# Attention stage with the second norm and the projection pulled one step ahead in a software pipeline

**Trace summary.** How to read it: one execution, slowest core, us unless ns; L and a number is a source line. 1 busy time by engine, 2 the same in 40 slices (tenths; PEclk the granted TensorE clock), 3 DMA queues, 4 the chain that set the end, 5 groups by cost and what they waited for, 6 DMA issues and landing times. The chain is left out here.

```text
span 1085.3 us, 21615 instructions
## 1 busy us (share of the span) xinstructions
PE 879.5 (81%) x6054; PEld 728.7 (67%) x6054; DVE 795.5 (73%) x2646; ACT 572.5 (53%) x1951; POOL 336.6 (31%) x307
## 2 busy tenths in 40 slices
PE   4999999667999999995589899899899615988800
PEld 3877777556999999995356566666667415877700
DVE  5898998585788888884647988988976854656625
ACT  2433443254434444330399888988888504666600
POOL 0000000003011111102421456645634572777840
PEclk9999999879999999998689999999988956999965
DMA  6465565278333334422221332322211004998879
GB/s 232 153 215 187 192 219 188 88 238 278 101 131 130 124 109 132 137 74 78 82 67 49 103 99 71 92 74 56 80 45 32 22 14 141 188 189 177 146 164 340
DMA packets 108293, 142.13 MB, mean 131 GB/s; under 512 B 17287, under 2 KB 89080, under 8 KB 106024
## 3 DMA queue, kind: packets, MB, share of 16 engines
q1 hardware_dynamic: 83496, 110.81, 32.0%
q0 software_dynamic: 20352, 26.01, 11.9%
q10 hardware_dynamic: 4352, 4.20, 1.1%
HBM read 80.90 MB, written 65.54 MB: 135 GB/s over the span
## 5 line engine op out<-in xcount | busy, mean ns | idle before, releaser
L1616 ACT ACTIVATE h_pr<-h_ps_s,h_mx 128x120 f32<-128x120 f32 x512 | 179.7, 386 | 19.8 <-DVE h_mx L1788 19.0
L1414 POOL DMA_INDIRECT rows_d<-h_row,h_dest x128 | 128.6, 1005 | 141.5 <-DVE h_dest L1932 105.3
L1616 ACT ACTIVATION_READ_ACCUMULATOR h_pr<-h_ps_s,h_mx 128x1 f32 x512 | 119.3, 233 | 0.0
L2059 POOL DMA_INDIRECT sums_d<-m_yo,m_tok x64 | 101.3, 1583 | 44.7 <-ACT m_yo L2142 20.1
L912 POOL DMA_INDIRECT e_xg_all<-xn_d,e_tok_of x40 | 42.0, 1050 | 193.9 <-DVE e_y_all L1246 150.5
L1073 ACT ACTIVATE e_hid_all<-e_ps_f,e_b 128x616 f32<-128x616 f32 x64 | 49.7, 776 | 89.8 <-PE e_ps_f L979 51.1
L1788 DVE TENSOR_REDUCE h_mx<-h_ps_s 128x4 f32<-128x480 f32 x128 | 82.7, 649 | 17.1 <-PE h_ps_s L1478 17.0
L994 PE MATMUL e_ps_y<-e_fc_hi,e_hid_hi 128*128 128x256 f32 (+1 forms) x320 | 92.3, 289 | 0.3 <-DVE e_fc_lo L1207 0.3
L1490 PE MATMUL h_ps_p<-consts,h_pr 128*120 128x128 f32 x512 | 84.3, 290 | 9.2 <-ACT h_pt L1626 8.3
L994 PE MATMUL e_ps_y<-e_fc_lo,e_hid_hi 128*128 128x256 f32 (+1 forms) x320 | 89.3, 279 | 0.0
L994 PE MATMUL e_ps_y<-e_fc_hi,e_hid_lo 128*128 128x256 f32 (+1 forms) x320 | 89.3, 279 | 0.0
(11 more groups left out here) (284 smaller groups left out, 2429.5 us busy)
## 6 DMA issues: line engine op xcount, KB each, us to landing
e_fc<-in_fc_t SPq DMA_DIRECT2D x16, 1024.0 KB, 5.2
rows_d<-a_empty_rows SPq DMA_DIRECT2D x32, 272.0 KB, 2.8
sums_d<-a_zeros SPq DMA_DIRECT2D x34, 256.0 KB, 3.3
m_xr<-rows_d SPq DMA_DIRECT2D x32, 272.0 KB, 3.5
m_part<-sums_d SPq DMA_DIRECT2D x32, 256.0 KB, 6.4
m_w<-in_moe_w SPq DMA_DIRECT2D x32, 192.0 KB, 3.8
y_d<-e_y_all SPq DMA_DIRECT2D x40, 128.0 KB, 1.7
a_x_in<-in_x SPq DMA_DIRECT2D x16, 256.0 KB, 3.2
```

Source lines behind the costliest of these rows:

```text
L1414: pool.indirect_dma_start(rows_d, bass.IndirectOffsetOnAxis(ap=dest[t.n % 3][:, n:n + 1], axis=0), row[t.n % 3][:, n // TOP1, :], None, bo ...
L1616: act.activation(pr[n % 4][:, h, :], ps_s[n % 4][:, h * CTX:(h + 1) * CTX], ACT.Exp, bias=mx[n % 4][:, h:h + 1], accum_out=sums[t.p][:, s, ...
L2059: pool.indirect_dma_start(sums_d[t.p], bass.IndirectOffsetOnAxis(ap=tok[t.q][:, c:c + 1], axis=0), yo[t.q][:, c, :], None, compute_op=ALU. ...
```

**Starting point.**

- median of 3 runs: 1084.97 us (1081.84 to 1091.86)
- the profiled execution: 1087.86 us, span 1085.3 us
- mean granted TensorE clock of the span: 0.911
- PE busy, share of the span: 879.5 us, 81%
- DVE busy: 795.5 us, 73%
- ACT busy: 572.5 us, 53%
- POOL busy: 336.6 us, 31%
- scatter of rows, POOL L1414, x128: 128.6 us busy, 141.5 us idle before them
- exps, ACT L1616, x512: 179.7 us busy, mean 386 ns, 19.8 us idle before them
- turns kept, ACT L1626, x128: 79.8 us busy, mean 624 ns, 15.1 us idle before them
- peaks, DVE L1788, x128: 82.7 us busy, mean 649 ns, 17.1 us idle before them

**Computes.**

```python
def _L1_xattn_ref(query, key_value, Wq, bq, Wk, bk, Wv, bv, Wo, bo):
    Q = query @ Wq.T + bq; K = key_value @ Wk.T + bk; V = key_value @ Wv.T + bv
    ...                                    # 16 heads of 16
    scores = jnp.einsum('bhqd,bhkd->bhqk', Q, K) / np.sqrt(HEAD_DIM)
    scores = jnp.where(causal[None, None], scores, -jnp.inf)
    attn = jax.nn.softmax(scores, axis=-1)
    out = jnp.einsum('bhqk,bhkd->bhqd', attn, V)
    return out.transpose(0, 2, 1, 3).reshape(B, SQ, D_MODEL) @ Wo.T + bo

def _L1_ffn_ref(x, gate_w, bias, W1, W3, W2, sw1, sw3, sw2):      # E = 32, K = 4
    scores = jax.nn.sigmoid((X @ gate_w.T).astype(jnp.float32))
    _, idx = jax.lax.top_k(scores + bias[None, :], K)
    w = jnp.take_along_axis(scores, idx, axis=-1)
    w = w / jnp.clip(jnp.sum(w, axis=-1, keepdims=True), 1e-12, None)
    pos = jnp.take_along_axis(jnp.cumsum(onehot, axis=0) - 1, eid[:, None], axis=1)[:, 0]
    ...                                    # rows go to slot (expert, pos), experts, sum

x = x + _L0_ffn_ref(_layernorm(x), ...)
x = x + _L1_xattn_ref(_layernorm(x), ctx_1024, ...)
x = x + _L1_ffn_ref(_layernorm(x), ...)
```

**Change tried.** In the lists of `phase_heads`:

- VectorE: the residual add, the moments, the variance, the Newton steps and the normalised rows of the second norm move from the step after the attention (places 0.2 to 4.4 of stage 5) into the attention's own step (6.15 to 7.3 of stage 4). Gate scores and routing move from stage 6 to stage 5, the prefix and the slots from the end of step 6 (5.7 to 6.6) to its beginning (0.35 to 0.95). The peaks of groups 5 to 7 are issued earlier (3.3, 4.3, 6), the second half of the mix later (3.45).
- ScalarE: the root of the second norm moves to 7.05 of stage 4, the copy of the turned rows and the gates' exp to the beginning of stage 5 (1.05, 2.05).
- TensorE: inverse sums at 2.3 and the two halves of the projection at 4.1 and 5.2 (they were at 3.3, 5.5 and 7.5); transposes of the normalised rows and gate scores at 0.5 and 1.25 of stage 5 (5.3 and 7.3); the prefix at 0.3 of stage 6 (5.6).
- The waits that keep the shared banks apart follow the new order, and the special places of the last steps are dropped.
- GpSimd's list is unchanged: the scatter of tile s-6 stands in step s at place 1, behind the gather of tile s.

```diff
             def turn_x(t):
                 pe.wait_ge(S["xn_done"], (t.n + 1) * HALVES)
-                wait(pe, S["pf_done"], t.n - 4)
+                wait(pe, S["pf_done"], t.n - 3)
...
             # inverse_sums
                 wait(pe, S["ot_done"], t.n)
-                wait(pe, S["ex_done"], t.n - 1)
+                wait(pe, S["ex_done"], t.n)
...
             def turn_x3(t):
                 pe.wait_ge(S["xn3_done"], (t.n + 1) * HALVES)
-                wait(pe, S["ot_done"], min(t.n + 2, BATCH))
+                pe.wait_ge(S["ot_done"], t.n + 1)
                 wait(pe, S["ex_done"], t.n)
...
             # prefix
                 wait(pe, S["cnt_done"], t.n)
-                wait(pe, S["q_done"], min(t.n + 5, BATCH) * DC)
+                wait(pe, S["q_done"], min(t.n + 4, BATCH) * DC)
...
             unrolled(pe, [[],
                            [],
-                           [(1.3, turn_x), (3.5, queries(0)), (4.4, queries(1)), (4.45, value_bias), (6.3, scores(0))],
+                           [(1.3, turn_x), (3.5, queries(0)), (4.15, queries(1)), (4.16, value_bias), (6.3, scores(0))],
                            [(0.2, scores(2)), (2.1, scores(4)), (4.2, scores(6))] + placed(turn, (1, 2, 3, 4, 5, 6, 7)),
-                           [(0, turn(NG - 1)), (1.2, attend(0)), (2.2, attend(1)), (3.3, inverse_sums), (5.5, project(0)),
-                            (7.5, project(1))],
-                           [(5.3, turn_x3), (7.3, gates)],
-                           [(5.6, prefix)]], BATCH,
-                     last={5.5: 3.7, 7.5: 3.8}, last_from=BATCH + 3)
+                           [(0, turn(NG - 1)), (1.2, attend(0)), (2.2, attend(1)), (2.3, inverse_sums), (4.1, project(0)),
+                            (5.2, project(1))],
+                           [(0.5, turn_x3), (1.25, gates)],
+                           [(0.3, prefix)]], BATCH)
...
                             placed(exps, range(8)) + placed(keep, (1.1, 2.1, 3.1, 4.1, 5.1, 6.1, 7.1)),
-                            [(0.1, keep(NG - 1)), (3.2, attended)],
-                            [(2.3, root3), (6.2, turned_x3)],
-                            [(0.5, gates)]], BATCH)
+                            [(0.1, keep(NG - 1)), (3.05, attended), (7.05, root3)],
+                            [(1.05, turned_x3), (2.05, gates)]], BATCH)
...
             unrolled(ve, [[],
-                           [(1.6, mix(0)), (2.6, mix(1)), (3.6, mix_done), (4.5, first_norm_var), (6.5, first_norm_a),
+                           [(1.6, mix(0)), (3.45, mix(1)), (4.0, mix_done), (4.5, first_norm_var), (6.5, first_norm_a),
                             (6.6, first_norm_b), (6.7, first_norm_c), (7.5, first_normed), (7.6, prepare)],
                            [(7.45, peaks(0))],
-                           placed(lambda n: peaks(n + 1), range(7)) + [(0.6, prepare_bias)],
-                           [(1.1, inverse), (1.2, inverse_spread), (3.4, attended)],
-                           [(0.2, add), (0.3, second_norm), (1.05, second_norm_var), (2.7, second_norm_a), (2.8, second_norm_b),
-                            (3.1, second_norm_c), (4.4, second_normed)],
-                           [(1.3, gates), (1.4, gate_score), (2.2, biased), (2.3, largest), (2.4, places), (2.5, experts),
-                            (3.2, one_hot), (3.3, any_hot), (3.5, count_a), (3.55, count_b), (4.1, own_scores), (4.2, chosen),
-                            (5.1, chosen_sum), (5.2, sum_guard), (5.3, sum_inverse), (5.4, row_tail), (5.7, prefix), (5.8, own_prefix), (6.05, position),
-                            (6.1, past_end), (6.5, past_end_far), (6.6, slot)]], BATCH,
-                     last={1.1: 0.1, 1.2: 0.15, 2.7: 1.45, 2.8: 1.5, 3.1: 1.55, 4.4: 1.6, 3.4: 1.7}, last_from=BATCH + 3)
+                           placed(lambda n: peaks(n + 1), (0, 1, 2, 3, 3.3, 4.3, 6)) + [(0.6, prepare_bias)],
+                           [(1.1, inverse), (1.2, inverse_spread), (3.4, attended), (6.15, add), (6.2, second_norm), (6.4, second_norm_var),
+                            (7.1, second_norm_a), (7.15, second_norm_b), (7.2, second_norm_c), (7.3, second_normed)],
+                           [(2.2, gates), (2.25, gate_score), (2.4, biased), (2.45, largest), (2.5, places), (2.55, experts),
+                            (3.5, one_hot), (3.55, any_hot), (3.6, count_a), (3.65, count_b), (4.1, own_scores), (4.2, chosen),
+                            (5.1, chosen_sum), (5.2, sum_guard), (5.3, sum_inverse), (5.4, row_tail)],
+                           [(0.35, prefix), (0.4, own_prefix), (0.5, position), (0.55, past_end), (0.9, past_end_far), (0.95, slot)]], BATCH)
```

**Forecast.** No engine alone was taken to set the pace, but a ring of three nearly full engines: TensorE, VectorE and ScalarE. Sum: 1085 - 8 + 3 - 9 = 1071 us, range 1057 to 1086.

**After the run.** Change in run time: +2.6%.

The changed kernel takes 1119.36 us (median of 4, 1112.17 to 1122.23) beside 1088.39 us for the one before on the same chip: ratio 1.0264, 95% interval 1.0209 to 1.032. The medians differ by 31.0 us; the ratio puts the loss at about 29 us. The profiled execution has a span of 1120.3 us, 35.0 us more than before, and a mean granted clock of 0.88.

The account below looks back on a forecast made before the run.

Parts of the forecast that it names:

- The clock: TensorE's 2.2 us wait a step before transposes of normalised rows goes, with fewer low-clock stretches: gain of 8 us.
- The new ring: At step's end VectorE waits for ScalarE's root before next peaks; ScalarE idles 1.5 us a step, net cost 3 us.
- The step that failed: Most of ScalarE's new idle time, 22 us in fifteen steps, replaces 27.1 us of its waits for peaks and turns.
- The end: Last three scatters at the stage's end: slots ready a step earlier, saving 7 to 9 us, taken as 9.
- The way to slower: The new wait adds its full 1.5 us every step and the clock falls as before: 1098 us; slower 0.09.

**Why the prediction was wrong.**

The prediction was 1071 us, 1057 to 1086, with faster most likely. The kernel took 1119.36 us, 2.6% more than before. The cause is that the steps of the attention stage became longer, in two ways of about the same size. The new order costs 24.6 us over the stage's steps in the traces at full clock, about 13 us of it because VectorE now does the second norm's Newton steps and rows, behind a wait for ScalarE's root, ahead of the next tile's first peaks, for which ScalarE then waits. And TensorE's clock is low for longer, which costs 24.1 us more than before. Outside these steps only 13.7 us came back, 6.4 of them at the stage's end.

**The measured loss, in parts.** Throwaway transposes on TensorE hold its clock up, so that the two orders can be compared at full clock. With eight of them a step the changed kernel ran its attention stage at a clock of 1.00 and took 1.0011 of the time before, where the plain changed kernel takes 1.0264: the low clock costs it 2.5%, about 27 us. The kernel before with the same kind of throwaway work took 0.9864: its own low clock cost it 1.4%, about 15 us, so that the clock adds 12 us to the loss. What is left between the two at full clock, 0.9864 to 1.0011, is 1.5%, about 16 us, the price of the new order itself less what its shorter end gives back. What the throwaway work itself costs is in both figures. The parts add up to the measured 2.6% by the way they are formed, so their sum tests nothing; and as each ratio has an interval of 0.6 to 0.7% to either side, 12 and 16 us can't be ranked.

The traces give a split of their own in the stage's fifteen steps from the first tile's h_o_t (the product of attention and inverse sums) to the last's: 297.1 us before, 345.8 us after; at full clock 283.7 us with the old order and 308.3 us with the new one. The order costs 24.6 us. The low clock costs 37.5 us after and 13.4 us before, 24.1 us more. Outside these steps the changed kernel wins 13.7 us: the end is 6.4 us shorter, the first tile 2.4 us earlier, and the stage behind 4.9 us shorter in this run. That leaves the 35.0 us between the two spans. Each figure is that of one trace.

**The clock, counted as a gain of 8 us: wrong in sign.** The prediction said that TensorE's wait of 2.2 us a step for the normalised rows lets the clock fall, and that with the wait gone half of the stretches would win back what this costs. The wait did go. But the mean clock of the stage went from 0.95 to 0.85, and the low clock costs 27 us where it cost 15. The change took gate scores and half of the projection from the end of the step, and TensorE now stands there 1.65 us, waiting for a kept turn of ScalarE, with shorter waits around it. The prediction had looked at the wait that goes and not at the one that comes. That this new wait is what lets the clock fall is argued from the traces and not shown by a run: in the changed kernel it stands in every full step, and in the longest of its low stretches, about 17 us, the clock fell within 1 us of the wait's end. As for the old wait, throwaway transposes ahead of it in the kernel before kept the clock at 1.00 and won 1.4%; since they held the clock from a busy place of the changed kernel too, this doesn't show that just this wait let it fall. The Trainium skill, "TensorE: Matmul & The Clock Gate", section "A second HAM failure mode: psum-queue depth-cycling", tells of another kernel, in which short idles of TensorE between groups of matmuls come so often that its clock swings between the two levels. The trace here is in line with that: the clock swings with no wait of TensorE's matmuls over 1.65 us in the changed kernel's steps.

**The new ring, counted at 3 us net: mis-sized.** The prediction told the mechanism rightly: VectorE waits for the second norm's root behind the last exps (0.78 us), the next tile's first peaks stand behind Newton steps and rows, and ScalarE stands 1.58 us (1.5 foretold, 22 us in fifteen steps). The step that failed is the one that took most of this off again, as taking the place of the 27.1 us in which ScalarE waited for peaks and turns already. It came on top: at full clock ScalarE waits 16.3 us for peaks and turns with the old order and 32.5 us with the new one, and a step is 21.0 us, not 19.7. With the first peaks put ahead of the second norm, and the clock held by throwaway work, ScalarE's wait for peaks fell from 21.9 to 7.4 us, the steps to 20.1 us and the kernel to 0.9886. So this order alone costs 1.25%, nearly all of the 1.5% between the old and the new order at full clock. In the traces the move took the stage's fifteen steps from 308.3 to 295.1 us, where the old order has 283.7; the 11.4 us that are left, 0.4 us a step in the middle and more in the first and last steps, weren't taken apart. The root looks like a link of it: with Newton steps that didn't wait for the root, ScalarE's wait for peaks was 9.4 us and not 21.9, in the trace of one of that kernel's longer runs. What the root is worth in time stays open, as that kernel's ratio, 1.0196 (1.009 to 1.0302), can't be told from the changed kernel's.

**The first peaks moved while the clock swings.** The same move of the first peaks with no throwaway work cut ScalarE's wait for peaks from 21.9 to 6.1 us. The kernel took 1113.78 us, ratio 1.0317 (1.0274 to 1.036), which shows no clear gain over 1.0264. In the traces the fourteen first steps became 7.3 us shorter, against 13.1 us for the same move with the clock held; the waits for gate scores and transposes grew from 8.9 to 15.5 us, from a TensorE whose mean clock was 0.85. That the swinging clock hides part of the ring rests on these single traces.

**The end, counted at 9 us: somewhat less.** From the last h_o_t to the end of the last scatter it took 38.8 us before and 32.4 us after, 6.4 us won.

**The range.** The way to slower was there at 1098 us, with 0.09 for any way to slower: the ring's full price, and the clock falling as before. It left no room for a clock that gets worse. With the ring at its full 22 us and a low clock that costs 12 us more, the prediction's own terms give 1085 + 22 - 9 + 12 = 1110 us, far outside the range and still 9 us short of the measured time.

**Left open.** What exactly makes the clock fall isn't settled. TensorE's idle time in the whole step doesn't sort the kernels: at full clock it is 1.8 us of 19.7 in the kernel before, whose clock falls, and 1.95 us of 21.04 in the changed kernel with throwaway work at the step's end, whose clock never does in these steps (2.8 us of 21.8 in the plain changed kernel). The longest single wait of TensorE's matmuls does sort them: 1.65 to 2.4 us in nearly every step of the kernels whose clock fell; with throwaway work at most 0.8 us (in the gap) and 1.15 us (in a busy place) in the changed kernel's full steps, and 1.5 us in those of the kernel before. But the clock didn't fall behind each of these waits, and their length doesn't tell how long it stays low, as the kernel before has the longer waits and the shorter low stretches. No run changed the length of one wait with the work left as it was, so more work in the step and a gap that it shortened weren't tried apart.

**What to carry to other kernels.**

When a reordering takes TensorE's work out of a place where it waits, look at the waits that come in the place of the one that goes, and at the granted clock beside them, before counting a removed wait as won. Compare steps at equal clock first, then ask what the clock adds: a few throwaway transposes a step are a quick way to hold it, and here they were also a gain of 1.4% for the kernel before. Count a new wait in full unless rows show that it can't stand beside the old ones. An edit that shortens another engine's wait may show little while the clock swings, so try it again with the clock held.

**What the runs showed that was not expected.**

- Added work made the kernel faster: eight throwaway transposes a step (1.04 us) took 2.5% off the changed kernel, 1.0264 to 1.0011.
- They did so in a busy stretch of the step as well (0.9996) as in the idle one.
- A stretch at the low level lasted 3.4 us in every second step of the kernel before and up to about 17 us after the change. TensorE showed 16.00 us busy of 16.00 inside the longest while ScalarE had 9.93 us of work: once low, TensorE alone set the pace.
